# Shared experts computed between the steps of the router, router weights split in the first stage, x brought in by four loads

### Which function is being tuned?

```python
x = x + 0.5 * L0_ffn(layernorm(x))      # 4-bit weights
x = x + L0_attn(layernorm(x))
x = x + 0.5 * L0_ffn(layernorm(x))
x = x + 0.5 * L1_ffn(layernorm(x))      # mixture of experts
x = x + L1_attn(layernorm(x))
x = x + 0.5 * L1_ffn(layernorm(x))

def L1_ffn(xf):
    scores = sigmoid(xf @ w_router)                      # [T, 32]
    sfc = scores + corr_bias
    # the 4 best of 8 groups of experts, by the sum of their 2 best; then the 6 best experts
    combine = weights scores[t, e] at the chosen experts, else 0
    eo = einsum('etm,emh->eth', silu(xf @ gate_w) * (xf @ up_w), down_w)
    routed = einsum('te,eth->th', combine, eo)
    shared = silu(xf @ sh_gate_w) * (xf @ sh_up_w) @ sh_down_w
    return routed + shared
```

### What was edited?

The two shared experts leave the plan. Their 8 turns (2 experts x 4 chunks) run in the route block, with operands, semaphores and buffers of their own: TensorE takes them between its matmuls for the router, and VectorE's and ScalarE's shares stand in fixed places between the steps of choosing. They have no weight to be multiplied with, so GpSimd has no part in them. The router's weights come in and are split once, at the end of the first stage. There x comes by four loads on ScalarE's queue, a chunk each, instead of one on SyncE's behind the scales, and the bits of unit 1 are taken ahead of the centring of chunk 0. The output rows of the router are turned into banks 2 and 3 by turns. The core of the diff:

```diff
-                    if u == 0:
-                        sp.dma_start(k.x[:], x_t).then_inc(x_in, 16)
-                        sp.dma_start(k.ident[:], ident).then_inc(x_in, 16)
...
+                    pe.wait_ge(x_in[c], 16)
...
-                pe.wait_ge(x_in, 32)
...
+                for c in range(NCH):
+                    act.dma_start(k.x[:, :, chunk(c)], x_t[:, :, chunk(c)]).then_inc(x_in[c], 16)
+                act.dma_start(k.ident[:], ident).then_inc(ident_in, 16)
+                act.dma_start(router_raw[:], router).then_inc(router_in, 16)
...
                 take_bits(0)
+                take_bits(1)
                 centre(0)
-                take_bits(1)
...
+                dve.wait_ge(router_in, 16)
+                nc.vector.tensor_copy(k.router_high[:], router_raw[:]).then_inc(router_split, 1)
+                dve.wait_ge(router_split, 1)
+                nc.vector.tensor_tensor(k.router_low[:], router_raw[:], k.router_high[:].bitcast(F32), ALU.subtract
+                                        ).then_inc(router_split, 1)
+                dve.wait_ge(router_split, 2)
...
-def route(nc, k, tag, w_router, bias, plan_consts, w_rows):
+def route_and_shared(nc, k, tag, bias, plan_consts, w_rows, w_split):
...
-                sp.dma_start(w_raw[:], w_router).then_inc(w_in, 16)
...
-                sp.wait_ge(ones_done, R + 1)
-                sp.dma_start(w_rows[NE:EX].rearrange("e c t -> e (c t)"), shared_rows[:]).then_inc(rows_stored, 16)
-                sp.wait_ge(rows_stored, 32 * R + 16)
...
+                for j in range(3):
+                    gate_up_piece(j, 0)
+                for i in range(SHARED_TURNS):
+                    more = i + 1 < SHARED_TURNS
+                    if more:
+                        gate_up_piece(0, i + 1)
+                        gate_up_piece(1, i + 1)
+                    down_piece(0, i)
+                    if more:
+                        gate_up_piece(2, i + 1)
+                    down_piece(1, i)
...
-                pe.wait_ge(w_ready, 2 * R + 2)
...
+                def gate_up(i, tiles=(0, 1, 2)):
+                    cols = chunk(i // 2)
+                    for j, out, freed in ((0, gate, acted_done[0]), (1, up, prod_done[0]), (2, tails, prod_done[1])):
+                        if j not in tiles:
+                            continue
+                        m = P if j < 2 else HALF + TAIL
+                        pe.wait_ge(gu_in[j], 16 * nth(i + 1))
+                        wait_after(pe, freed, i)
+                        for kt in range(KT):
+                            w, w_low = gu[j][:, 0, kt, 0:m], gu[j][:, 1, kt, 0:m]
+                            nc.tensor.matmul(out[0:m, :], w, k.xn_high[:, kt, cols], start=kt == 0, stop=False)
+                            nc.tensor.matmul(out[0:m, :], w, k.xn_low[:, kt, cols], start=False, stop=False)
+                            last = nc.tensor.matmul(out[0:m, :], w_low, k.xn_high[:, kt, cols], start=False, stop=kt == KT - 1)
+                        last.then_inc(gu_done[j], 1)
+
+                def down_head(i):
+                    pe.wait_ge(dn_in[0], 16 * nth(i + 1))
+                    pe.wait_ge(h_split[0], nth(i + 1))
+                    if i % 2 == 0 and i:
+                        pe.wait_ge(y_added, NCH * R + i // 2)
+                    for kt in range(KT):
+                        w = slice(kt * P, kt * P + P)
+                        nc.tensor.matmul(y[kt][:], dn[0][:, 0, w], h_high[:], start=i % 2 == 0, stop=False)
+                        nc.tensor.matmul(y[kt][:], dn[0][:, 0, w], h_low[:], start=False, stop=False)
+                        last = nc.tensor.matmul(y[kt][:], dn[0][:, 1, w], h_high[:], start=False, stop=False)
+                    last.then_inc(down_done[0], 1)
+
+                def down_tail(i):
+                    pe.wait_ge(dn_in[1], 16 * nth(i + 1))
+                    pe.wait_ge(h_split[1], nth(i + 1))
+                    z = slice(0, HALF + TAIL)
+                    for kt in range(KT):
+                        w = slice(kt * P, kt * P + P)
+                        nc.tensor.matmul(y[kt][:], dn[1][z, 0, w], h_tail[z, :], start=False, stop=False)
+                        last = nc.tensor.matmul(y[kt][:], dn[1][z, 1, w], h_tail[z, :], start=False, stop=i % 2 == 1)
+                    last.then_inc(down_done[1], 1)
+
+                def shared_turn(i):
+                    more = i + 1 < SHARED_TURNS
+                    if more:
+                        gate_up(i + 1, (0, 1))
+                    down_head(i)
+                    if more:
+                        gate_up(i + 1, (2,))
+                    down_tail(i)
+
+                gate_up(0)
                 for c in range(NCH):
                     pe.wait_ge(tanh_done, NCH * R + c + 1)
                     for t in range(4 * c, 4 * c + 4):
                         last = nc.tensor.transpose(turn_bank[:, t * NE:(t + 1) * NE], half_tanh[:, t * P:(t + 1) * P],
                                                    k.ident[0:NE, 0:NE])
                 last.then_inc(turned, 1)
+                for i in range(5):
+                    shared_turn(i)
                 pe.wait_ge(weight_done, R + 1)
                 for c in range(NCH):
+                    if c >= 2:
+                        pe.wait_ge(rows_out, NCH * R + c - 1)
                     for t in range(4 * c, 4 * c + 4):
-                        last = nc.tensor.transpose(logit_bank[c][0:NE, t % 4 * P:t % 4 * P + P], weight[:, t, 0:NE], k.ident[:])
+                        last = nc.tensor.transpose(back_bank[c % 2][0:NE, t % 4 * P:t % 4 * P + P], weight[:, t, 0:NE], k.ident[:])
                     last.then_inc(back, 1)
-
-
+                shared_turn(5)
                 pe.wait_ge(placed, R + 1)
                 nc.tensor.matmul(turn_bank[0:EX, 0:NCH], before, active[:], start=True, stop=True)
                 nc.tensor.matmul(turn_bank[0:EX, NCH:2 * NCH], ones, active[:], start=True, stop=True
                                  ).then_inc(listed, 1)
+                shared_turn(6)
                 pe.wait_ge(one_hot, R + 1)
                 nc.tensor.matmul(turn_bank[0:1, 0:NCH * EX], number, at_place[:].rearrange("e c j -> e (c j)"),
                                  start=True, stop=True).then_inc(listed, 1)
+                shared_turn(7)
...
-                nc.scalar.preload_act_table(ACT.Tanh)
+                nc.scalar.preload_act_table(ACT.Silu)
...
+                def shared_turn(i):
+                    gates(i, 0)
+                    if i:
+                        h_high_part(i - 1, 1)
+                    h_high_part(i, 0)
+                    gates(i, 1)
...
+                act.wait_ge(cleared, R + 1)
+                for i in range(6):
+                    shared_turn(i)
                 for c in range(NCH):
                     act.wait_ge(back, NCH * R + c + 1)
-                    nc.scalar.activation(row_out[:, c], logit_bank[c][0:NE, :], ACT.Copy).then_inc(rows_out, 1)
+                    nc.scalar.activation(row_out[:, c], back_bank[c % 2][0:NE, :], ACT.Copy).then_inc(rows_out, 1)
+                shared_turn(6)
+                shared_turn(7)
+                h_high_part(SHARED_TURNS - 1, 1)
...
+                def product(i, part):
+                    dve.wait_ge(acted_done[part], nth(i + 1))
+                    wait_after(dve, h_split[part], i)
+                    if part == 0:
+                        dve.wait_ge(gu_done[1], nth(i + 1))
+                        nc.vector.tensor_tensor(prod[0][:], acted[0][:], up[:], ALU.mult).then_inc(prod_done[0], 1)
+                    else:
+                        nc.vector.tensor_tensor(prod[1][UT], acted[1][UT], tails[UT, :], ALU.mult).then_inc(prod_done[1], 1)
+
...
+                def h_low_part(i, part):
+                    dve.wait_ge(h_high_done[part], nth(i + 1))
+                    if part == 0:
+                        nc.vector.tensor_tensor(h_low[:], prod[0][:], h_high[:].bitcast(F32), ALU.subtract
+                                                ).then_inc(h_split[0], 1)
+                    else:
+                        nc.vector.tensor_tensor(h_tail[GT], prod[1][UT], h_tail[UT].bitcast(F32), ALU.subtract
+                                                ).then_inc(h_split[1], 1)
+                def add_chunk(c):
+                    dve.wait_ge(down_done[1], nth(2 * c + 2))
+                    for kt in range(KT):
+                        x = k.x[:, kt, chunk(c)]
+                        add = nc.vector.scalar_tensor_tensor(out=x, in0=y[kt][:], scalar=0.5, in1=x,
+                                                             op0=ALU.mult, op1=ALU.add)
+                    add.then_inc(y_added, 1)
+
+                def first_half(i):
+                    if i:
+                        h_low_part(i - 1, 1)
+                    product(i, 0)
+                    if i and i % 2 == 0:
+                        add_chunk(i // 2 - 1)
+
+                def second_half(i):
```

(128 more changed lines are left out.)

8 lines of the change are left out of this document (5 added, 3 removed).

### What did one profiled run look like?

One profiled execution on the slowest core, in us unless ns is written; L12 is line 12 of the kernel. 1 busy time (PEld: TensorE's weight loads), 2 busy tenths in 40 slices (PEclk: granted clock), 3 DMA queues, 4 the chain that ended last, 5 costly groups with the idle time before them and its releaser, 6 DMA issues. The chain is left out here.

```text
span 3078.3 us, 48334 instructions
## 1 busy us (share of the span) xinstructions
PE 2733.8 (89%) x13056; PEld 2185.4 (71%) x13056; DVE 1788.3 (58%) x2671; ACT 1507.8 (49%) x3107; POOL 778.5 (25%) x639
## 2 busy tenths in 40 slices
PE   3799978989897999589999889989899897699998
PEld 2588757778775888367787568768677685478776
DVE  6345557778684455545555447657476575555554
ACT  2444357667674444233333266666656664233333
POOL 3500023222224200033433231211312211243333
PEclk7899989999998999699999889999999998799999
DMA  4345411101011355067777411111211110477777
GB/s 161 120 156 189 140 44 34 32 27 36 27 37 53 126 192 192 13 215 240 241 241 243 126 58 33 50 41 31 58 34 41 48 34 5 144 242 244 238 244 228
DMA packets 208260, 358.56 MB, mean 116 GB/s; under 512 B 23436, under 2 KB 52620, under 8 KB 207756
## 3 DMA queue, kind: packets, MB, share of 16 engines
q1 hardware_dynamic: 206032, 351.63, 36.3%
q10 hardware_dynamic: 2176, 6.29, 0.5%
HBM read 298.56 MB, written 59.28 MB: 116 GB/s over the span
## 5 line engine op out<-in xcount | busy, mean ns | idle before, releaser
L754 POOL TENSOR_TENSOR acted_f<-acted_f,w_all_f 128x512 f32<-128x512 f32 x254 | 329.0, 1295 | 600.4 <-ACT acted_f L831 586.7
L1534 ACT ACTIVATE probs_a<-probs_a,minus_peak_a 128x256 f32<-128x256 f32 (+1 forms) x512 | 239.2, 470 | 31.9 <-DVE minus_peak_a L1682 31.9
L1262 POOL TENSOR_TENSOR wi_low_a<-w_in_a,wi_high_a 128x256 fp32r<-128x256 f32 (+1 forms) x98 | 98.7, 1008 | 531.2 <-ACT wi_high_a L1503 531.2
L625 DVE TENSOR_TENSOR prod_f<-acted_f,banks 128x512 f32<-128x512 f32 x128 | 87.9, 687 | 236.0 <-ACT acted_f L592 236.0
L870 DVE TENSOR_TENSOR h_tail_f<-prod_f,h_tail_f 48x512 fp32r<-48x512 f32 x127 | 167.2, 1317 | 98.6 <-ACT h_tail_f L839 98.6
L837 ACT ACTIVATE h_high_f<-prod_f 128x512 fp32r<-128x512 f32 x127 | 80.3, 632 | 274.7 <-DVE prod_f L860 267.1
L1262 POOL TENSOR_TENSOR wo_low_a<-w_out_a,wo_high_a 128x256 fp32r<-128x256 f32 x128 | 120.8, 944 | 351.4 <-ACT wo_high_a L1508 351.4
L775 PE MATMUL banks<-xn_low_f,gu_f 128*128 128x512 f32 x508 | 199.5, 393 | 0.0
L774 PE MATMUL banks<-xn_high_f,gu_f 128*128 128x512 f32 x508 | 199.3, 392 | 0.1
L776 PE MATMUL banks<-xn_high_f,gu_f 128*128 128x512 f32 x508 | 197.9, 390 | 0.0
L862 DVE TENSOR_TENSOR prod_f<-acted_f,banks 48x512 f32<-48x512 f32 x127 | 87.8, 692 | 181.3 <-POOL acted_f L754 181.1
(11 more groups left out here) (300 smaller groups left out, 7914.7 us busy)
## 6 DMA issues: line engine op xcount, KB each, us to landing
gu_f<-expert_split SPq DMA_DIRECT2D x381, 256.0 KB, 3.1
dn_f<-expert_split SPq DMA_DIRECT2D x254, 256.0 KB, 3.6
expert_split<-ex_split_f SPq DMA_DIRECT2D x96, 512.0 KB, 3.0
w_all_f<-combine_rows SPq DMA_DIRECT2D x127, 256.0 KB, 3.8
ex_raw_f<-in_ffn_raw SPq DMA_DIRECT2D x96, 256.0 KB, 3.4
w_out_a<-in_attn_o SPq DMA_DIRECT2D x128, 128.0 KB, 2.1
w_qk_a<-in_attn_qk SPq DMA_DIRECT2D x64, 256.0 KB, 2.6
w_in_a<-in_attn_q SPq DMA_DIRECT2D x66, 128.0 KB, 2.0
```

Of the source, the lines that this page charges most:

```text
L754: nc.gpsimd.tensor_tensor(acted[i][z].unsqueeze(1), acted[i][z].unsqueeze(1), w_all[z, bass.ds(n & 1, 1)], ALU.mult).then_inc(weighted[i], 1)
L1262: nc.gpsimd.tensor_tensor(low, raw, high.bitcast(F32), ALU.subtract).then_inc(done, 1)
L1534: last = nc.scalar.activation(row, row, ACT.Exp, bias=minus_peak[b][:, i, s:s + 1], accum_out=total[b][:, i, s:s + 1])
```

### What were the times without the change?

| | |
|---|---|
| time, median of 3 | 3080.9 us |
| the profiled execution, its own time | 3080.06 us |
| its span in the profile | 3078.3 us |
| TensorE busy | 2733.8 us (89%) |
| VectorE busy | 1788.3 us (58%) |
| ScalarE busy | 1507.8 us (49%) |
| GpSimd busy | 778.5 us (25%) |
| granted TensorE clock, mean | 0.944 of full speed |

### Did it help?

Change in run time: -1.2%.

The changed kernel took 3046.57 us (median of 4 runs, 3036.04 to 3049.32), the kernel before beside it 3083.28 us (3075.16 to 3086.88): a ratio of 0.9878, 95% interval 0.9847 to 0.991, so about 37 us less.

A forecast was written before the change was run, and what follows sets the result against it. TensorE was taken to pace the experts stage and VectorE's choosing chain the route stage; 52 - 39 = 13 us saved per layer, 26 in two, plus 8 in the first stage: 34 us less, 3047 us, range 3022 to 3078.

The forecast's parts named there:

- The experts stages lose 8 turns of 6.5 us, 52 us each.: Experts stage, paced by TensorE: 28 matmuls of 0.232 us make a 6.5 us turn; 8 turns fewer save 52 us.
- The route stage grows from 47 to 82 us, with 4 more allowed.: Start of route to first routed matmul: about 82 us instead of 47, plus some 4 us for handoffs.
- the walk through the fixed order: Route stage: following both engines' interleaved steps, with turns needing VectorE and ScalarE products before down matmuls, gives about 82 us.
- the allowance: Route stage: some 4 us more for handoffs, on top of about 82 us.
- The router's weights no longer load, which frees most of the wait before the first logit.: Route stage: most of the 8.35 us wait before the first logit goes, already counted in the 82 us walk.
- The first stage ends 8 us earlier.: First stage: x's first quarter lands around 6 to 7 us, the normalising chain follows; about 8 us less.
- The way to the other side, the lower clock level in the route stage,: Shared turns' matmuls, broken by waits, run at lower clock: 85 us more, 3132 us; slower was given 0.09.
- the 39 that were counted: Route stage's growth per layer in us, set against 52 us saved in experts: 13 us less per layer.

### Why the prediction came out near, and which step missed

The forecast was 3047 us against 3081 before, 34 us less; measured were 3046.57 against 3083.28, 37 us less. The main cause of the gain is the place of the shared experts' turns (a turn is one shared expert on one chunk of tokens): TensorE does them while VectorE chooses experts, so that each route stage grew by 35 us where the experts stage behind it lost 48 to 53. With the same turns in the same stage but all behind the router's plan, and the rest of the change kept, the kernel took 3082.17 us, no different from before (ratio 0.9998, interval 0.9977 to 1.0019); with them between the router's steps, and nothing else of the change, it took 3055.26 us (ratio 0.991).

- **The experts stages lose 8 turns of 6.5 us, 52 us each.** They lost 48.1 and 52.7 us. The second agrees. The first had 55 turns in 368.0 us, 6.69 us a turn, where before it had 63 in 416.1, 6.60; other runs with 55 turns there took 363.9 to 369.1 us, so this is within what one run differs from another.
- **The route stage grows from 47 to 82 us, with 4 more allowed.** It took 83.4 us in the first mixture layer and 82.5 in the second, so the walk through the fixed order held, and the allowance was not needed. TensorE had 68 us of work in it and VectorE 53; each filled the other's waits, and the stage is shorter than the 100.1 us that the same work took one after the other.
- **The router's weights no longer load, which frees most of the wait before the first logit.** The wait went from 8.35 to 3.9 us, so about half of it was freed. With this and the new first stage alone the kernel took 3074.05 us (ratio 0.9961), with a route stage 3.6 us shorter. The cause was named too narrowly: before, VectorE split the weights at 2604.09 us, right behind a memset of its own that ended at 2604.06, so the split stood behind VectorE's memsets, and the trace does not show that the load was late.
- **The first stage ends 8 us earlier.** This step missed in size: it was 4.5 us (3.3 to 4.5 in the three kernels that have this first stage). That x's first quarter would land around 6 to 7 us came from no row of the trace before, but was near (TensorE used it at 7.97); the step took the normalising chain to follow x alone. In VectorE's order the chain's first reciprocal stands behind the unpacking of the first weights, and that waits for the scales, whose loads now ran beside all of x: GpSimd's first product of signs and scales started at 13.84 us instead of 8.19, and the reciprocal came at 22.55 us, though TensorE and ScalarE had its input ready at 16.40. With three quarters of x held back until the scales were in, GpSimd started at 10.01, but the stage gained nothing, as TensorE then stood 4.47 us for the second quarter, whose mean it sums ahead of the first quarter's variance; with that sum moved back as well, the feed-forward's first matmul came at 90.80 us, 7.8 us ahead of before. The Trainium skill says in "DMA: Bandwidth & Descriptors", section "Issuing engines are not separate DMA queues", that transfers started by different engines end up on the same 16 DMA engines and interleave. The traces agree: with x on ScalarE's queue GpSimd waited for the scales, on SyncE's, until 13.84 us, and with only a quarter of x there until 10.01.
- **The way to the other side, the lower clock level in the route stage,** which would have cost 85 us, hardly came. The granted clock of the route stage was 0.91, where it had been 0.57: in the second layer TensorE ran at the lower level (1.2 GHz) at the stage's start and once more from 2603 to 2609 us, after it had stood 3.8 us for the first product of a shared turn. The second time covers 14 matmuls, so by the distances below about 14 x 0.20 = 2.8 us (an estimate). Matmuls at either level start 0.43 us and 0.23 us apart:

```profile
2603.19 0.77 PE L1025 MATMUL banks<-xn_high_f,gu_sh_f 128*128 128x512 f32 x1 [3.80 <-DVE prod_sh_f L1146]
...
2604.18 0.63 PE L1027 MATMUL banks<-xn_high_f,gu_sh_f 128*128 128x512 f32 x1
2604.61 0.63 PE L1025 MATMUL banks<-xn_high_f,gu_sh_f 128*128 128x512 f32 x1
...
2611.44 0.39 PE L1026 MATMUL banks<-xn_low_f,gu_sh_f 128*128 128x512 f32 x1
2611.67 0.39 PE L1027 MATMUL banks<-xn_high_f,gu_sh_f 128*128 128x512 f32 x1
```

The first stage gave 3.5 us less than forecast and the first experts stage 4 us less, while each route stage grew by 35 us instead of the 39 that were counted; these offset one another. That the sum came so near owes something to that, which is luck, and to the few us by which runs of one kernel differ.

### What carries over to other kernels?

Where one engine works through a long serial chain and another stands idle, look for independent work that the idle engine can do between the chain's steps. Here that made the stage 82.5 us long; the same work put behind the chain made it 100.1 us, and moving it there gained nothing. Count such a stage by a walk through the fixed order of every engine, not by the sum of the busier one (68 us here). When a large load moves to another queue, look at which small loads it now runs beside: here TensorE got x 6.3 us earlier, but GpSimd's first product, which needs the scales, came 5.6 us later. Issuing three quarters of x later did not mend that alone; with a new order on TensorE it did. The new order alone was not run.

### What did the runs show of the hardware?

While GpSimd multiplied signs and scales in the first stage, products on VectorE with both inputs in SBUF stood. In the changed kernel two of them took 3.98 us, from 18.32 to 22.30, around a GpSimd product from 18.51 to 22.01:

```profile
18.32 3.98 DVE L271 SCALAR_TENSOR_TENSOR dq_done<-dq_bits,dq_signed_scale 128x256 f32<-128x256 f32 x2
18.51 3.50 POOL L242 TENSOR_TENSOR dq_signed_scale<-dq_sign,dq_scale 128x1536 f32<-128x1536 f32 x1 [1.24 <-DMA dq_scale<-in_ffn_scales]
...
22.75 0.69 DVE L296 TENSOR_TENSOR diag_dq<-ident,rstd_dq 128x512 f32<-128x512 f32 x1
```

In the kernel that has only the first stage and the router's weights of the change, the same two took 0.75 us, ahead of GpSimd, and the VectorE operation that met GpSimd's product there took 3.70 us instead of 0.69:

```profile
18.54 0.75 DVE L271 SCALAR_TENSOR_TENSOR dq_done<-dq_bits,dq_signed_scale 128x256 f32<-128x256 f32 x2
19.18 3.72 POOL L242 TENSOR_TENSOR dq_signed_scale<-dq_sign,dq_scale 128x1536 f32<-128x1536 f32 x1 [1.70 <-DMA dq_scale<-in_ffn_scales]
...
19.75 3.70 DVE L296 TENSOR_TENSOR diag_dq<-ident,rstd_dq 128x512 f32<-128x512 f32 x1
```

The Trainium skill describes this in "SBUF — State Buffer", section "SBUF: two separate sides": when a VectorE operation has two inputs in SBUF and GpSimd reads SBUF too, the one that starts first holds a shared pair of ports for its whole instruction, and the other waits. The traces agree: the stretched operation ended within 0.6 us of GpSimd's in both. A VectorE operation with one input in a PSUM bank did not stand: in the kernel with x held back and TensorE's sums reordered, the subtraction of the mean from x took 1.22 us inside a GpSimd product, as long as it took in the changed kernel at 11.79 us, when GpSimd was idle:

```profile
23.75 3.43 POOL L249 TENSOR_TENSOR dq_signed_scale<-dq_sign,dq_scale 128x1536 f32<-128x1536 f32 x1 [6.30 <-ACT dq_sign L199]
23.84 1.22 DVE L291 TENSOR_TENSOR centred_dq<-x,bank 128x1024 f32<-128x1024 f32 x1
```

In the kernel with the first stage and the router's weights alone, a reciprocal 3 us earlier (19.54 us instead of 22.55) was lost again at once by such a wait: GpSimd's product for the third unit of weights (unit 2) came at 26.97 us in both.
